# Keys and values of both wide layers computed ahead; score banks in a ring of three; reads in pieces of four heads

## The chip, the cores and the metric

One core of a Trainium2 chip. The metric is the device time of the program in microseconds (us); lower is better. TensorE (PE) multiplies matrices into PSUM (eight banks of 512 f32 per partition), VectorE (DVE) and ScalarE (ACT) read PSUM and work on SBUF, GpSimd (POOL) works on SBUF, and SyncE (SP) issues all DMAs of this kernel, in program order. Engines run their own instruction lists in order and meet through semaphores.

## What is computed

Five layers over x and a context ctx_2048, both (4, 256, 256) in f32: B = 4 batches of S = 256 tokens of C = 256 channels. Layer 0 is a masked attention with 16 heads, layer 1 an RWKV block, layer 2 grouped-query attention with 32 heads of 8, and the last has two cross attentions with 16 heads of 128 (here the wide layers) and an MLP. The change touches what the last one does with the context:

```
def _cross_attention(q_in, kv_in, wq, bq, wk, bk, wv, bv, wo, bo, bias_k, bias_v):
    qh = (q_in @ wq + bq).reshape(b, q_len, H, K)        # H = 16, K = 128
    kh = (kv_in @ wk + bk).reshape(b, t, H, K)
    vh = (kv_in @ wv + bv).reshape(b, t, H, K)
    kh = concatenate([kh, bias_k]); vh = concatenate([vh, bias_v])
    logits = einsum('bqhk,bthk->bhqt', qh, kh) / sqrt(K)
    ctx = einsum('bhqt,bthk->bqhk', softmax(logits), vh).reshape(b, q_len, H * K)
    return ctx @ wo + bo
x = x + _cross_attention(layernorm1(x), ctx_2048, wq1, ...)
x = x + _cross_attention(layernorm2(x), ctx_2048, wq2, ...)
```

Keys and values of both depend on ctx_2048 and the weights alone, not on x. The grouped-query layer computes softmax(q k' + mask) v for 4 query heads per key head.

## The kernel before

Six stages follow one another: small_attention(0), rwkv_block, stacked_attention (grouped-query), wide_attention(0), wide_attention(1), mlp. Each works batch by batch. At the end of a batch (in the grouped-query stage: once, at its end) the four compute engines meet and SP releases them (meet, lead, lines 288 to 303).

**Keys and values ahead, for the second wide layer only (KEPT = (1,), line 172).** 64 units, UNITS = B * HEADS3, run inside the RWKV stage. A unit is project_ahead (line 1414: two accumulating matmuls of 512 columns into one PSUM bank), copy_ahead (line 1429: ScalarE copies the bank into one half of ahead_out, after the store of unit u - 2 has landed) and store_ahead (line 1441: SP stores 256 KB into wide_values or wide_keys in device memory). load_kept (line 1454) reads a batch's keys and values back, 2 MB each, into one of two sets, kept[b % 2]. TensorE waits for both at the batch's start.

**First wide layer.** project_qk and project_values (from line 490) compute queries, keys and values of head h + 2 while head h is weighed, with all four weights of the layer in weights_a; fetch_k on ScalarE and fetch_qv on VectorE take them from banks J0 and J1. wide_attention (line 2064) has both ways, chosen by held = a in KEPT.

**Grouped-query stage (line 989).** Its loop is written out by hand: `for at in range(-LEAD2, LAST)`, -12 to 63, in the program of each engine. I call a round of it a turn; there are eight to a half batch (n = at // 8), i = at % 8, and two half batches to a batch of four. In a turn TensorE does transposed_scores(at) (two bf16 matmuls of 512 columns, into TT in even turns, OO in odd ones, two banks each), two fills (scores of later heads into S0 and S1, whose maxima VectorE takes), in odd turns the weighing (bank J1), and jobs by i, all through bank J0: queries and keys of the batch after next, transposes of maxima and results, output projection. VectorE adds the mask to the transposed scores and takes the maxima; in turns 2 and 6 of eight (BY_POOL) ScalarE copies the scores and POOL adds the mask. ScalarE takes the exponentials of the turn before and then serves the jobs.

SP's order in this stage is stacked_sp (line 966). At a batch's start it issues key_rows_sp and query_rows_sp for the next batch, 9 and 18 transfers from SBUF to SBUF of 64 KB or less each (lines 905 and 912), and between them and later the rows of maxima and one weight of the first wide layer per batch. The fill of turn 16b + 4 is the first to need the next batch's rows.

Of the kernel before, what the change touches and what calls it, by code (L numbers as in the profile page):

```python
# [14 lines left out]
P = 128  # L15
# [46 lines left out]
def build(nc, d, out):  # L62
    with ExitStack() as ctx:
# [25 lines left out]
        weights_a = sb("weights_a", [P, 4 * 4096])  # L89
# [67 lines left out]
        def wide_weights(region):  # L157
            q, k, v, o = (region[:, i * 4096:(i + 1) * 4096] for i in range(4))
            return (q.rearrange("p (k n) -> p k n", k=KC), k.rearrange("p (k n) -> p k n", k=KC),
                    v.rearrange("p (k n) -> p k n", k=KC), o.rearrange("p (h n) -> p h n", h=HEADS3))  # L160

        wide = [wide_weights(weights_a[:, :]),
                (early[:, 0:4096].rearrange("p (k n) -> p k n", k=KC), None, None,
                 early[:, 4096:8192].rearrange("p (h n) -> p h n", h=HEADS3))]


        def kept_set(region):
# [9 lines left out]
        wide_keys = nc.dram_tensor("wide_keys", [P, B, HEADS3, S], F32).ap()  # L177
        wide_values = nc.dram_tensor("wide_values", [P, B, TQ, HEADS3 * DIM3], F32).ap()
        fc1 = weights_a[:, 0:KC * FF].rearrange("p (k n) -> p k n", k=KC)
        fc2 = weights_a[:, KC * FF:KC * FF + FF // P * C].rearrange("p (m n) -> p m n", m=FF // P)  # L180
# [28 lines left out]
        start_all = sb("start_all", [P, B, KC * DIM1])  # L209
# [5 lines left out]
                   "mask0", "ctxT", "w0", "w1", "w2", "mask2T", "wide0", "wide1", "ahead", "fc")}  # L215
# [13 lines left out]
        kept_landed = [sem(f"kept_landed_{i}") for i in (0, 1)]  # L229
# [148 lines left out]
        def front_pool_ctx(layer, pool, b):  # L378
            if layer in (3, 4) and layer - 3 not in KEPT:
                pool.tensor_copy(aT[:, :, :], ctxT[:, :, bass.ds(b * S, S)]).then_inc(aT_ready, 1)  # L380

# [38 lines left out]
        def batches(eng, name, layer, main):  # L420

            if layer - 3 in KEPT:
# [69 lines left out]
        def project_qk(pe, a, g, h):  # L492

            wq, wk = wide[a][:2]
            if g >= 1:
                pe.wait_ge(q_ready, g)
                if a not in KEPT:
                    pe.wait_ge(k_ready, g)
            for o, (wt, src) in enumerate(((wq, hT),) if a in KEPT else ((wq, hT), (wk, aT))):
                for k in range(KC):  # L500
                    mm = pe.matmul(J0[:, o * S:(o + 1) * S], wt[:, k, h * P:(h + 1) * P], src[:, k, 0:S],  # L501
                                   start=(k == 0), stop=(k == KC - 1))
            mm.then_inc(qk_done, 1)

        def project_values(pe, a, g, h):

            if a in KEPT:
                return
            wv = wide[a][2]
            t = h % 2  # L510
            if t == 0 and g >= 2:
                pe.wait_ge(v_ready, g // 2)
            for k in range(KC):
                mm = pe.matmul(J1[:, t * S:(t + 1) * S], aT[:, k, t * P:(t + 1) * P],  # L514
                               wv[:, k, (h - t) * P:(h - t + 2) * P], start=(k == 0), stop=(k == KC - 1))
            if t == 1:
                mm.then_inc(v_done, 1)

        def project_head(pe, a, g, h):
            project_qk(pe, a, g, h)  # L520
            project_values(pe, a, g, h)

        def fetch_k(act, a, g, h):
            if a in KEPT:
                return
            act.wait_ge(qk_done, g + 1)
            act.wait_ge(q_ready, g + 1)
            act.activation(QK[:, h % 2, 1, S:T], head_cols(f"bias_k{a + 1}")[:, h:h + 1], ACT.Copy)
            act.activation(QK[:, h % 2, 1, 0:S], J0[:, S:2 * S], ACT.Identity,  # L529
                           bias=head_cols(f"bk{a + 1}")[:, h:h + 1]).then_inc(k_ready, 1)  # L530

        def fetch_qv(dve, a, g, h):
# [4 lines left out]
            if h % 2 == 1 and a not in KEPT:  # L537
                dve.wait_ge(v_done, g // 2 + 1)
                dve.tensor_copy((V, OT)[h // 2 % 2][:, :, :], two(J1)).then_inc(v_ready, 1)
# [10 lines left out]
        def bias_rows_pe(pe, a):  # L550

            pe.wait_ge(loaded[f"wide{a}"], 16 * (2 if a in KEPT else 4))
            pe.wait_ge(dm_ready, 3 * a + 3)
            for h in range(HEADS3):
                mm = pe.matmul(S0[0:17, 0:C], dm[:, h * 17:(h + 1) * 17], wide[a][3][:, h, :],
# [10 lines left out]
        def small_attention(layer):  # L566
# [179 lines left out]
            def pool_program(pool):  # L746
# [4 lines left out]
                def main(b, b_before, following, b_next):  # L751
# [3 lines left out]
                    front_pool_ctx(following, pool, b_next)  # L755
# [86 lines left out]


# [94 lines left out]
        BANKS2 = [TT, OO]  # L938
# [13 lines left out]
        def dve_sums(at):  # L952
# [1577 lines left out]
```

## Time and profile before

| | us |
|---|---|
| median of 3 runs (1547.28 to 1557.21) | 1552.07 |
| the profiled execution, its own time | 1550.53 |
| its span, first to last instruction | 1548.7 |

| engine | busy us | share of the span |
|---|---|---|
| TensorE matmuls | 1372.8 | 89% |
| TensorE weight loads | 984.2 | 64% |
| VectorE | 833.2 | 54% |
| ScalarE | 559.6 | 36% |
| GpSimd | 214.0 | 14% |

The granted TensorE clock was 0.929 of full speed (2.4 GHz) over the span. Stages by the trace: small attention to 232 us, RWKV to 527, grouped-query loop to 778 with a tail to 796.5, first wide layer to 1183.2, second to about 1480, MLP to 1549. The share of busy time is a mean over stages with different limits; a matmul's duration holds a latency after its columns, so back-to-back matmuls overlap in their durations, and the distance of their starts is the price. In the list of waits, "issue" is time in which an engine waited for nothing that the profile could name.

### The profile page before, as it was taken

The page shows a single profiled execution, that of the slowest core. Times are in us where ns is not written, and L with a number is a line of the kernel's source. Part 1 is how long each engine was busy: PE and PEld are TensorE (multiplying, and loading weights), DVE is VectorE, ACT ScalarE, POOL GpSimd, SP SyncE. Part 2 cuts the span into 40 slices and gives each one's busy share as a digit, 9 for nine tenths or more (in the row PEclk, how much of TensorE's full clock was granted, in tenths as well). Part 3 has the DMA queues.
Part 4 walks back from the last instruction along what each step waited for, and adds up shares of the span by engine and source line. Part 5 has one row for each costly group of instructions (what it writes and reads, how often), then busy time and mean ns, then how long its engine had stood idle before and what let it go on. Part 6 is the DMA issues. An engine that isn't in the chain of part 4 may idle for free. (4 is left out here: it accounts for less than half of the span.)

```text
span 1548.7 us, 19599 instructions
## 1 busy us (share of the span) xinstructions
PE 1372.8 (89%) x6501; PEld 984.2 (64%) x6512; DVE 833.2 (54%) x2394; ACT 559.6 (36%) x1467; POOL 214.0 (14%) x415
## 2 busy tenths in 40 slices
PE   4999989999998367687789999999999999999997
PEld 3776766566575222232268888787886777777776
DVE  2555547677574166687745355353552736455511
ACT  1444333433443124343534244242441424233322
POOL 2210211112122123142410000000000000000000
PEclk8999989999999657676799999999999999999999
DMA  9100001111202322422142000000004030300000
GB/s 317 51 1 0 1 8 41 68 69 48 96 24 74 77 33 64 93 30 66 55 141 78 1 0 0 0 0 0 1 1 154 10 109 1 109 1 1 1 1 27
DMA packets 53976, 71.62 MB, mean 46 GB/s; under 512 B 4136, under 2 KB 47112, under 8 KB 51720
## 3 DMA queue, kind: packets, MB, share of 16 engines
q1 hardware_dynamic: 53896, 70.62, 14.8%
q8 instruction: 42, 0.69, 0.2%
q14 instruction: 38, 0.31, 0.1%
HBM read 46.69 MB, written 17.83 MB: 42 GB/s over the span
## 5 line engine op out<-in xcount | busy, mean ns | idle before, releaser
L2192 ACT ACTIVATE PT<-TT 128x512 f32<-128x512 f32 x128 | 76.4, 597 | 219.9 <-PE TT L2105 131.7
L535 DVE TENSOR_SCALAR QK<-J,cols 128x256 f32<-128x256 f32 x128 | 61.8, 483 | 106.9 <-PE J L501 106.7
L729 ACT ACTIVATE probs<-masked,maxes 128x256 f32<-128x256 f32 x128 | 64.0, 501 | 111.2 <-DVE maxes L778 111.2
L2261 DVE COPY km<-TT 128x256 f32<-128x256 f32 x128 | 53.5, 418 | 72.3 <-PE TT L2118 72.3
L2227 POOL COPY On<-probs 128x2 f32<-128x2 f32 x128 | 24.2, 189 | 479.9 <-DVE probs L2255 479.9
L778 DVE CUSTOM_DVE_ANT_0 masked<-S,mask_b 128x256 f32<-128x256 f32 x128 | 49.3, 422 | 74.7 <-PE S L655 73.5
L2105 PE MATMUL TT<-ident,probs 128*128 128x128 f32 x512 | 79.2, 278 | 10.8 <-DVE probs L2255 10.8
L1304 DVE CUSTOM_DVE_ANT_0 mask_b<-S,early 128x256 f32<-128x256 f32 x128 | 48.8, 419 | 65.5 <-PE S L1002 47.6
L2255 DVE TENSOR_SCALAR probs<-probs,inv 128x257 f32<-128x257 f32 x256 | 79.0, 351 | 4.5
L2105 PEld LDWEIGHTS TT<-ident,probs 128*128 128x128 f32 x512 | 58.0, 142 | 35.2 <-DVE probs L2255 31.3
L2184 ACT ACTIVATE probs<-S,maxes 128x257 f32<-128x257 f32 x128 | 59.5, 473 | 57.2 <-DVE maxes L2247 56.8
L2247 DVE TENSOR_REDUCE maxes<-S 128x1 f32<-128x257 f32 x128 | 48.5, 420 | 37.3 <-PE S L2095 37.0
L501 PE MATMUL J<-hT,weights_a 128*128 128x256 f32 x256 | 66.5, 382 | 0.7 <-ACT QK L529 0.7
L501 PE MATMUL J<-hT,early 128*128 128x256 f32 x256 | 67.1, 385 | 0.0
L514 PE MATMUL J<-weights_a,aT 128*128 128x256 f32 x256 | 65.7, 379 | 0.0
L501 PE MATMUL J<-aT,weights_a 128*128 128x256 f32 x256 | 65.6, 378 | 0.0
L674 PEld LDWEIGHTS OO<-V,PT 128*128 128x128 f32 x512 | 62.9, 194 | 0.3
L674 PE MATMUL OO<-V,PT 128*128 128x16 f32 x512 | 62.7, 255 | 0.0
L2184 ACT ACTIVATE probs<-OO,maxes 128x257 f32<-128x257 f32 x128 | 59.4, 474 | 0.7
L2001 DVE TENSOR_TENSOR_SCAN early<-km,early 128x256 f32<-128x256 f32 x64 | 57.2, 935 | 2.4 <-issue 2.4
L1002 PE MATMUL S<-early,weights_a 72*128 72x256 bf16 x128 | 30.8, 359 | 30.6 <-DVE early L1304 15.4
L2124 PE MATMUL OO<-early,km 128*128 128x256 f32 x256 | 56.6, 379 | 0.0
(333 smaller groups left out, 3036.8 us busy)
## 6 DMA issues: line engine op xcount, KB each, us to landing
wide_values<-weights_a SPq DMA_DIRECT2D x32, 256.0 KB, 2.0
wide_keys<-weights_a SPq DMA_DIRECT2D x32, 256.0 KB, 2.1
weights_a<-in_L_xattn_wv SPq DMA_DIRECT2D x2, 2048.0 KB, 9.1
weights_a<-in_L_xattn_wk SPq DMA_DIRECT2D x2, 2048.0 KB, 11.2
early<-wide_keys SPq DMA_DIRECT2D x2, 2048.0 KB, 13.9
early<-wide_values SPq DMA_DIRECT2D x2, 2048.0 KB, 14.8
weights_a<-wide_keys SPq DMA_DIRECT2D x2, 2048.0 KB, 8.3
weights_a<-wide_values SPq DMA_DIRECT2D x2, 2048.0 KB, 12.7
```

The source lines that it names most:

```text
L501: mm = pe.matmul(J0[:, o * S:(o + 1) * S], wt[:, k, h * P:(h + 1) * P], src[:, k, 0:S], start=(k == 0), stop=(k == KC - 1))
L514: mm = pe.matmul(J1[:, t * S:(t + 1) * S], aT[:, k, t * P:(t + 1) * P], wv[:, k, (h - t) * P:(h - t + 2) * P], start=(k == 0), stop=(k == ...
L535: dve.tensor_scalar(QK[:, h % 2, 0, 0:S], J0[:, 0:S], head_cols(f"bq{a + 1}")[:, h:h + 1], scale, ALU.add, ALU.mult).then_inc(q_ready, 1)
L674: mm = pe.matmul(O_[qt][:, h * dim:(h + 1) * dim], PT[:, i % 2, (hh * TQ + st) * P:(hh * TQ + st + 1) * P], V[:, st, kv:kv + dim], start=( ...
L729: ins = act.activation(probs[:, i % 2, hh * S:(hh + 1) * S], masked[:, i % 2, hh * S:(hh + 1) * S], ACT.Exp, bias=maxes[:, qt, h:h + 1], s ...
L2001: ins = dve.tensor_tensor_scan(state[j % 2][:, half, 1:S + 1], wT[:, half, :], kv[j % 2][:, half, :], start[:, half, j:j + 1], ALU.mult, A ...
L2105: mm = pe.transpose(T0[:, st * S + qt * P:st * S + (qt + 1) * P], P_[h % 2][:, qt, st * P:(st + 1) * P], ident[:, :])
L2124: pe.matmul(O_[qt][:, 0:C], avT[:, h, qt * P:(qt + 1) * P], wo[:, h, :], start=(h == 0), stop=False)
L2184: ins = act.activation(P_[h % 2][:, qt, 0:T], L_[h % 2][qt][:, 0:T], ACT.Exp, bias=maxes[:, qt, h:h + 1], accum_out=sums[:, qt, h:h + 1])
L2192: act.activation(PT[:, h % 2, :], T0[:, :], ACT.Copy).then_inc(pt_ready, 1)
L2255: ins = dve.tensor_scalar(P_[h % 2][:, qt, :], P_[h % 2][:, qt, :], inv[:, qt, h:h + 1], None, ALU.mult)
L2261: dve.tensor_copy(avT[:, h, :], T1[:, 0:S]).then_inc(av_ready, 1)
```

## The change

Both wide layers now read back keys and values that are computed ahead. The 64 units of the first wide layer (numbers 64 to 127) run in the grouped-query stage, one in each of the turns -4 to 59, all through bank O1. To free that bank the transposed scores use a ring of three banks, T0, T1, O0, with a semaphore count for each half (e = 2 at, 2 at + 1), and mask additions and score copies are cut in two halves of 512. SP's order in that stage is written by turn, with one unit store in each. wide_attention loses the branch that isn't held, fetch_qv becomes fetch_q, fetch_k and the copies of ctxT go. load_kept reads in four pieces of four heads, each with its own semaphore. The wait for mask2T moves to turn 0. Weight regions move in weights_a and early; start_all is carved from early. The units' functions (project_ahead, copy_ahead, store_ahead) stay as they are but for the layer index. The core of the diff:

```diff
-        KEPT = (1,)
-        kept = [kept_set(early[:, 8192:]), kept_set(weights_a[:, 4096:])]
-        ahead_v = weights_a[:, 12288:16384].rearrange("p (k n) -> p k n", k=KC)
-        ahead_k = weights_a[:, 8192:12288].rearrange("p (k n) -> p k n", k=KC)
+        PIECE = 4
+        kept = [kept_set(weights_a[:, :]), kept_set(early[:, 8192:])]
+        ahead_v = [weights_a[:, i:i + 4096].rearrange("p (k n) -> p k n", k=KC) for i in (8192, 12288)]
+        ahead_k = [weights_a[:, i:i + 4096].rearrange("p (k n) -> p k n", k=KC) for i in (0, 8192)]
...
+        def load_kept(sp, a, b):
+            for piece, landed in enumerate(kept_landed[b % 2]):
+                first, last = piece * PIECE, (piece + 1) * PIECE
+                sp.dma_start(kept[b % 2][0][:, first:last, 0:S], wide_keys[a][:, b, first:last, :])\
+                    .then_inc(landed, 16)
+                sp.dma_start(kept[b % 2][1][:, :, first * P:last * P], wide_values[a][:, b, :, first * P:last * P])\
+                    .then_inc(landed, 16)
...
-        BANKS2 = [TT, OO]
+        RING2 = [T0, T1, O0]
+        FIRST_UNIT = -4
+        def unit_of(at):
+            return UNITS + at - FIRST_UNIT if 0 <= at - FIRST_UNIT < UNITS else None
...
+            for at in range(-LEAD2, LAST):
+                n, i = at // CHUNKS2, at % CHUNKS2
+                b = n // 2
+                if i == 0 and n % 2 == 0 and n >= 0 and b + 1 < B:
+                    if b > 0:
+                        sp.wait_ge(st_done, 4 * b * CHUNKS2)
+                    key_rows_sp(sp, b + 1, b + 1)
+                    query_rows_sp(sp, b + 1, b + 1)
+                if unit_of(at - 1) is not None:
+                    store_ahead(sp, unit_of(at - 1))
+                if i == 5 and 0 <= n + 1 < STEPS2:
+                    max_rows_sp(n + 1)
+                if at == 6:
+                    load_ahead("k")
+                if at == 38:
+                    sp.wait_ge(ahead_done, UNITS + 32)
+                    load_wide(0, "q")
+                if at == 54:
+                    sp.wait_ge(key_rows_landed, 16 * 9 * B)
+                    sp.wait_ge(query_rows_landed, 16 * 18 * B)
+                    sp.wait_ge(loaded["wide0"], 16)
+                    load_wide(0, "o")
+            wait_stored(sp, 0)
+            load_kept(sp, 0, 0)
...
                     for gg in range(2):
                         kv = 2 * (2 * gp + gg) + j
-                        mm = pe.matmul(BANKS2[at % 2][:, gg * 512:(gg + 1) * 512],
...
+                        e = 2 * at + gg
+                        if e >= 3 and on_pool((e - 3) // 2):
+                            pe.wait_ge(copied2, act_halves(e - 3))
+                        elif e >= 3:
+                            pe.wait_ge(sum_ready, dve_halves(e - 3))
+                        pe.matmul(RING2[e % 3][:, :], k_rows[b % 2][0:75, kv, kt * P:(kt + 1) * P],
...
                     both_jobs(n, i)
+                    if unit_of(at) is not None:
+                        u = unit_of(at)
+                        if u == UNITS:
+                            pe.wait_ge(loaded["ahead_v0"], 16)
+                        elif u == UNITS + UNITS // 2:
+                            pe.wait_ge(loaded["ahead_k0"], 16)
+                        pe.wait_ge(ahead_copied, u)
+                        project_ahead(pe, O1, u)
...
                     if i == 6 and n >= 1:
                         fetch_on(n - 1, J0)
+                    if unit_of(at - 1) is not None:
+                        copy_ahead(act, O1, unit_of(at - 1))
...
-                project_qk(pe, 0, 0, 0)
+                project_head(pe, 0, 0, 0)
...
-                project_values(pe, 0, 0, 0)
...
                     def logits(h):
                         if h >= AHEAD:
                             pe.wait_ge(q_ready, h - AHEAD + 1)
-                            if not held:
-                                pe.wait_ge(k_ready, h - AHEAD + 1)
                             pe.wait_ge(exp_ready, h - 1)
-                        keys = kept[b % 2][0][:, h, :] if held else QK[:, h % 2, 1, 0:T]
+                        if h % PIECE == 0:
+                            pe.wait_ge(kept_landed[b % 2][h // PIECE], 16 * 2 * (2 * a + b // 2 + 1))
...
-                elif i == 4:
+                elif i in (3, 4):
                     for b in range(B):
                         lead(sp, 1)
                         if b + 2 < B:
-                            load_kept(sp, b + 2)
+                            load_kept(sp, i - 3, b + 2)
+                        elif i == 3:
+                            load_kept(sp, 1, b + 2 - B)
```

## Rows read from the trace of the kernel before

**Rows 1.** Busy time by window: us, then PE, PEld, DVE, ACT, POOL busy (count), clock, DMA, GB/s

```profile
527.00:780.00 253.00, 179.06 (x808) 71.27 (x809) 172.08 (x624) 101.18 (x128) 79.66 (x112) 0.70 0.25 57
```

**Rows 2.** Waits of TensorE, 550 to 760 us: total us, times, longest

```profile
PE S L1002 <- issue: 27.0, 3, 12.1
...
PEld S L1002 <- DVE early L1304: 50.2, 64, 2.5
```

**Rows 3.** Busy time by window: batches of the two wide layers

```profile
796.70:892.40 95.70, 92.97 (x459) 79.36 (x459) 45.28 (x130) 34.80 (x115) 4.44 (x19) 1.00 0.25 89
...
1083.70:1183.20 99.50, 96.70 (x474) 79.23 (x474) 44.41 (x129) 34.05 (x112) 4.42 (x21) 1.00 0.00 1
...
1183.30:1258.50 75.20, 69.61 (x331) 55.13 (x331) 40.02 (x122) 25.90 (x83) 4.11 (x21) 0.97 0.23 85
1258.50:1332.50 74.00, 69.39 (x331) 54.72 (x331) 40.07 (x122) 25.90 (x83) 3.79 (x18) 0.98 0.16 58
1332.50:1405.60 73.10, 67.93 (x331) 53.65 (x331) 40.06 (x122) 25.91 (x83) 3.82 (x19) 1.00 0.16 58
```

**Rows 4.** Groups by line: busy us, mean ns, then idle before (keys, values of layer one)

```profile
L514 PE MATMUL J<-weights_a,aT 128*128 128x256 f32 x256 | 65.7, 379 | 0.0
L501 PE MATMUL J<-aT,weights_a 128*128 128x256 f32 x256 | 65.6, 378 | 0.0
```

**Rows 5.** Timeline, RWKV stage's end: start, us, engine, line, operation [idle before, releaser]

```profile
482.73 3.59 PE L1425 MATMUL S<-ctxT,weights_a 128*128 128x512 f32 x8
...
487.98 6.09 SPq L905 DMA_DIRECT2D early<-weights_a  x9
...
505.93 1.00 SPq L1450 DMA_DIRECT2D wide_keys<-weights_a  x2
...
514.50 0.69 ACT L1438 ACTIVATE weights_a<-S,cols 128x512 f32<-128x512 f32 x1 [14.21 <-DMA wide_keys<-weights_a]
```

**Rows 6.** Timeline, grouped-query stage: first row issue, end of wait, next row issue

```profile
559.60 5.92 SPq L905 DMA_DIRECT2D early<-weights_a  x9
...
586.67 1.01 PE L1002 MATMUL S<-early,km 72*128 72x256 bf16 x4 [12.12 <-issue]
...
617.86 6.00 SPq L905 DMA_DIRECT2D early<-weights_a  x9
```

**Rows 7.** Timeline of TensorE, grouped-query stage at full clock

```profile
652.46 1.06 PE L1032 MATMUL J<-early 128*32 128x512 f32 x8
...
655.29 0.60 PE L1018 MATMUL TT<-km,early 75*128 75x512 bf16 x2
655.72 0.60 PE L1002 MATMUL S<-early,weights_a 72*128 72x256 bf16 x4
```

**Rows 8.** Timeline of ScalarE in turns 1 and 2 of an odd half batch

```profile
605.12 0.58 ACT L1181 ACTIVATE QT<-J 128x512 f32<-128x512 f32 x1
605.60 1.01 ACT L1169 ACTIVATE masked<-TT 128x1024 f32<-128x1024 f32 x1
606.50 1.05 ACT L1164 ACTIVATE early<-PT 128x1024 f32<-128x1024 f32 x1
607.96 1.57 ACT L879 ACTIVATE weights_a<-J,bq_scaled 128x256 f32<-128x256 f32 x4 [0.40 <-PE J L317]
```

**Rows 9.** Groups by line: VectorE operations on PSUM of 512 and 1024 elements

```profile
L788 DVE COPY PT<-TT 128x512 f32<-128x512 f32 x64 | 43.9, 687 | 10.6 <-PE TT L663 10.6
L1315 DVE TENSOR_TENSOR PT<-OO,early 128x1024 f32<-128x1024 f32 x32 | 39.1, 1221 | 6.6 <-ACT early L1164 4.1 <-PE OO L1018 2.5
```

**Rows 10.** Timeline of TensorE at the grouped-query stage's end

```profile
778.48 1.07 PE L1032 MATMUL J<-early 128*32 128x512 f32 x8 [1.50 <-ACT early L1164]
...
784.90 1.02 PE L501 MATMUL J<-aT,weights_a 128*128 128x256 f32 x4
785.76 1.03 PE L514 MATMUL J<-weights_a,aT 128*128 128x256 f32 x4
```

**Rows 11.** Busy time by window, after the first wait of the grouped-query stage

```profile
590.00:618.00 28.00, 23.93 (x124) 9.46 (x116) 21.47 (x87) 15.60 (x22) 11.34 (x16) 0.83 0.21 77
```

More of the change, by code:

```diff
@@ L228, in build @@
         ahead_stored = [sem(f"ahead_stored_{i}") for i in (0, 1)]
-        kept_landed = [sem(f"kept_landed_{i}") for i in (0, 1)]
+        kept_landed = [[sem(f"kept_landed_{i}_{p}") for p in range(HEADS3 // PIECE)] for i in (0, 1)]
         kept_bias = sem("kept_bias")
@@ L490, in build, with project_head, fetch_q @@
         logits_done = step("logits_done")
-        def project_qk(pe, a, g, h):
-            wq, wk = wide[a][:2]
+        def project_head(pe, a, g, h):
             if g >= 1:
                 pe.wait_ge(q_ready, g)
[L497 to L502, printed above, removed]
-            mm.then_inc(qk_done, 1)
[L505 to L532, printed above, removed]
+            for k in range(KC):
+                mm = pe.matmul(J0[:, 0:S], wide[a][0][:, k, h * P:(h + 1) * P], hT[:, k, 0:S],
+                               start=(k == 0), stop=(k == KC - 1))
+            mm.then_inc(qk_done, 1)
+        def fetch_q(dve, a, g, h):
             scale = float(DIM3) ** -0.5
@@ L838, in small_attention, with unit, project_ahead @@
             programs["dve"].append(dve_program)
+        UNITS = B * HEADS3
+        def unit(u):
+            a, n = 1 - u // UNITS, u % UNITS
+            if n < UNITS // 2:
+                return a, n // 8, n // 4 % TQ, n % 4, None, None
+            return a, None, None, None, n % (UNITS // 2) // 2, n % 2
+        def project_ahead(pe, bank_, u):
+            a, b, t, quarter, h, pair = unit(u)
+            for k in range(KC):
+                if h is None:
+                    mm = pe.matmul(bank_[:, :], ctxT[:, k, b * S + t * P:b * S + (t + 1) * P],
+                                   ahead_v[a][:, k, quarter * 512:quarter * 512 + 512],
+                                   start=(k == 0), stop=(k == KC - 1))
+                else:
+                    mm = pe.matmul(bank_[:, :], ahead_k[a][:, k, h * P:(h + 1) * P],
+                                   ctxT[:, k, pair * 512:pair * 512 + 512], start=(k == 0), stop=(k == KC - 1))
+            mm.then_inc(ahead_done, 1)
@@ new lines, in copy_ahead @@
+        def copy_ahead(act, bank_, u):
+            a, h = unit(u)[0], unit(u)[4]
+            act.wait_ge(ahead_done, u + 1)
+            if u >= 2:
+                act.wait_ge(ahead_stored[u % 2], 16 * (u // 2))
+            if h is None:
+                act.activation(ahead_out[:, u % 2, :], bank_[:, :], ACT.Copy).then_inc(ahead_copied, 1)
+            else:
+                act.activation(ahead_out[:, u % 2, :], bank_[:, :], ACT.Identity,
+                               bias=head_cols(f"bk{a + 1}")[:, h:h + 1]).then_inc(ahead_copied, 1)
@@ L950, in on_pool, with dve_halves, act_halves @@
             return at % CHUNKS2 in BY_POOL
-        def dve_sums(at):
-            return sum(not on_pool(c) for c in range(at + 1))
+        def dve_halves(e):
+            return sum(not on_pool(c // 2) for c in range(e + 1))
+        def act_halves(e):
+            return sum(on_pool(c // 2) for c in range(e + 1))
         def pool_sums(at):
@@ L2110, in weigh @@
                         pe.wait_ge(pt_ready, h + 1)
-                        if h >= AHEAD and not held:
-                            pe.wait_ge(v_ready, h // 2)
                         if h >= 1:
@@ L2264, in fetch_ahead @@
                         dve.wait_ge(logits_done, h + 1)
[L2265 to L2267 removed]
+                        fetch_q(dve, a, h, h + AHEAD)
                     maxima(0)
```

219 lines of the change are left out of this document (69 added, 150 removed).

## The prediction

> **What bounds the kernel now.** I began with the busy times by stage. In the grouped-query stage TensorE has 179 us of work in 253 us and a mean granted clock of 0.70 [rows 1]. There is free time in it, and part of its work is only long because the clock is half. The waits of that stretch say what it waits for: VectorE's maxima most of the time, and three times, 27 us in all, something the profile calls issue [rows 2]. Then the batches of the two wide layers side by side. A batch of the first takes 95.7 us with TensorE busy for 93.0, a batch of the second, whose keys and values are read back from memory, takes 73.1 to 75.2 us with 68 to 70 busy [rows 3]. So the first wide layer is bound by TensorE, and the work the change takes out lies on its path.
>
> **First wide layer: what is removed.** Its key and value projections are two groups of 65.6 and 65.7 us [rows 4], 131 us in all, but 131 is not the gain: with them gone the layer has the second layer's program, where ScalarE and VectorE waits show. So I price it by that layer: 75.2 + 74.0 + 73.1, and for the last batch 74.0 plus the 3.8 us by which the last batch before exceeds the others (the bias rows of the next layer), 77.8. Sum 300.1 against 386.5 (796.7 to 1183.2) [rows 3]: **-86.4 us**. Loop code becomes straight code, as the second layer's is, so the price has that in it. Pieces of four heads let TensorE begin on a quarter of a read; all these reads are issued a batch ahead and have 73 us for 4 MB, so the piece waits cost and give nothing. The first read is issued after the last unit is stored, four chunks and an 18 us tail before it is needed. At the stage's end four projections (head 0 and 1, keys and values) leave the path, about 0.86 us each [rows 10]: **-3.4 us**. Sure terms: -89.8.
>
> **Grouped-query stage: what is added.** 64 units go in, one at the end of each chunk's turn from -4 to 59. A unit on TensorE is 1.8 us (eight records, two units, 3.59) [rows 5]. On ScalarE it is a 512-wide copy, 0.6 to 0.7 us [rows 5, 8]; on SP one store. VectorE's mask additions are cut in two: one of 1024 takes 1.22 us, a 512-wide PSUM read 0.69 [rows 9], so at most 0.16 x 48 = 8 us on an engine that has about 30% free [rows 1]; I take 0 on the path. The stage no longer waits for the mask at its start (about 4 us), and four units before chunk 0 lengthen those turns by about as much: 0.
>
> The price hangs on one thing: all units use one bank, O1. Before unit u TensorE waits for the copy of unit u-1, and ScalarE has that copy last in its turn, behind the exponentials and behind every copy of this turn's TensorE results. So in each turn TensorE stands still until ScalarE is through. With clock 1.0: scores 0.43 and fills about 0.47, the weighing every second turn 1.0 [rows 7]. Turn by turn, within the eight of a half batch:
> - turns 0 and 4: 0.9 + 1.8, copy just in time: 2.75.
> - turn 1: weighing ends at 1.9, the copy of its result (0.58 [rows 8]) at 2.65, unit copy at 3.25, unit: 5.1.
> - turns 2 and 6 are those whose mask POOL adds. ScalarE copies the scores until 1.5, then the exponentials (1.05 [rows 8]) until 2.5, then the unit copy: 3.2 + 1.8 = 5.0. In turn 6 one more copy: 5.4.
> - turn 3: 1.9 + 0.5 + 1.8 = 4.2. Turn 5: maxima transposed and copied first: 5.15. Turn 7: 3.7, or 5.5 with the output projection (even half batches).
> An odd half batch is thus 34.0 us, an even one 35.9, against 31 in which twelve turns ran before (586.67 to 617.86, [rows 6]). Where the next batch's queries are prepared (half batches 1 and 3), turn 0 gains 1.85, turn 1 1.7, turn 2 1.8 (the four query copies, 1.57 [rows 8], lie ahead of the unit copy): 39.4.
>
> **The queue it is moved past.** SP issues key and query rows at the start of three batches, 27 transfers. Before, from 559.60 on; TensorE goes on for four turns and then waits for them until 586.67, 27 us later [rows 6]. After, SP must issue these ahead of unit stores that ScalarE's double buffer needs. What that does stands in the trace once, at the end of the RWKV stage: rows issued at 487.98, the next stores only from 505.93, and ScalarE waits 14.2 us for a store until 514.50 [rows 5], 26.5 us after the rows began. In the changed stage SP starts about where it did before; unit copies of turns 0 and 1 still find free halves, that of turn 2 doesn't. TensorE then stops at turn 2's unit instead of at turn 4's fills, and all other engines behind it. SP's start is about 560.3, as before. Release 26.5 us after it, then a copy (0.6) and a unit at half clock (3.6): turn 3 starts at 560.3 + 26.5 + 4.2 = 591.
>
> Dates of the loop. Turns 3 to 7: 20.3 (half batch 0), then 39.4: 650.7. SP starts again 2.7 before that (it waits for the turn-15 copy), 648.0 + 30.7 = 678.7; then 23.0 + 39.4: 741.1; SP at 738.4, 769.1; then 23.0 + 34.0: 826.2. Last batch: 35.9, then four turns with units 17.0 and four without 12.3: 891.4. Before, the loop ended at about 777, just ahead of the last weighing [rows 10]. **+114 us.**
>
> **The clock.** In the stretch after the first stop the clock was 0.83 with TensorE busy for 23.9 of 28 us [rows 11]; the new turns leave about a quarter of each free, in pieces of 1 to 2.4 us, and a mean of 0.88 would cost about 20 us. Bounds: 0 (never below full) and 25. I take 6, since a turn in which ScalarE sets the pace hides part of a slower start.
> The Trainium skill (TensorE: Matmul & The Clock Gate, What's actually happening) says that activity lifts the gate and idleness brings it back; if a denser stage meant the full clock outside the three stops, this term would be 0 and the time 1576. This trace shows 0.83 even between the stops, so it doesn't settle it.
>
> **Sum.** 1548.7 + 114 + 6 - 86.4 - 3.4 = 1578.9. The profiled execution's own time is 1550.5 (span plus 1.8) and the median 1552.1, 3.4 above the span, so **1582 us**.
>
> **Rivals.**
> 1. Faster: the copies don't set the pace, TensorE's work does. Mechanism: ScalarE is only busy for 101 of 253 us [rows 1]; if its copy of u-1 always ends before TensorE gets to the unit, turns are 2.7 and 3.7 plus jobs, and the same dates (591, 637, 665, 713, 741, 786, 838) give +61 instead of +114, at full clock 1523 us. It takes over if less than 0.3 us of each wait survives; it is against the ScalarE rows, where score copy and exponentials alone take 1.95 us from the end of the scores [rows 8].
> 2. The stores don't wait for the rows' landing, only for SP's issue. Then release is at 17.9 + 0.4 + 2 = 20.3 us, TensorE gets to turn 4's fills, which wait for the rows in any case: 6.5 to 7.5 us less, three times: 1560. In [rows 5] the wait ended 8.6 us after the first of the next stores was issued at 505.93, and speaks against it. The Trainium skill (DMA: Bandwidth & Descriptors, Queues, rings and completion order) says that completion isn't first in, first out for an issuing engine, which would allow a store to overtake.
> 3. The stage keeps its clock of 0.7. Then TensorE's part of the some 54 turns outside the stops (3.3 us each, 180 us) is up to 40% longer instead of 3%. Taking half to two thirds of that as seen: +35 to +50 on 1576, so 1611 to 1626.
> 4. The change doesn't do what it says: the wide layer doesn't get to the second layer's 74 us, since reads of 4 MB per batch are late. Against: the second layer has the same reads, and its batches vary by 2.1 us only [rows 3]. 5 us at most, inside the range.
>
> **Chances.** Forecast with its neighbours (1567 to 1605): 0.45. Rival 1, and cases near it, below 1536: 0.15. Rival 2, and between the two (half of the copy waits survive, 1552): 0.25. Rival 3: 0.15. A measurement of this kernel can tell about 1% (15.5 us) from no change. So faster 0.15, within 1% 0.25, slower 0.60. The range reaches from the upper part of rival 1 to the lower part of rival 3: 1530 to 1612; the forecast alone has 1562 to 1602.
>
> **What would show it.** (a) Batches of the first wide layer of 73 to 78 us; if it stays above 80, term one is wrong. (b) In the loop, waits of TensorE for ScalarE's ahead copies of 1 to 2.4 us in turns 1, 2, 5 and 6, some 50 us in all; if they are below 15, rival 1. (c) Three waits of ScalarE for a store, each some 12 to 16 us, in place of TensorE's three of 27 us in all; if they end some 20 us after the first row issue, rival 2. (d) A grouped-query stage about 110 us longer than before; a granted clock of 0.8 to 0.9 outside the stops, 0.5 in them. What would make the sum wrong most is (b): it carries about 53 us, more than the distance to no change.

## The result and the profile after

| | before | after |
|---|---|---|
| median of 4 runs each, us | 1554.49 (1547.28 to 1557.21) | 1575.01 (1570.46 to 1575.62) |
| ratio after to before, 95% interval | | 1.014 (1.0101 to 1.018) |
| the profiled execution, its own time | 1550.53 | 1570.46 |
| its span | 1548.7 | 1568.6 |
| granted TensorE clock over the span | 0.929 | 0.951 |

The change makes the kernel 1.4% slower, 20.5 us by the medians and 19.9 us between the two profiled executions, whose traces are read below. The forecast was 1582 us and slower.

Where the 19.9 us are: the first wide layer (its first GpSimd instruction) starts at 909.77 instead of 796.72, +113.05. Its four batches, to 1209.05, take 299.3 us against 386.5: -87.3. What follows takes 359.5 instead of 365.4: -5.9.

The first wide layer, by window (us, then PE, PEld, DVE, ACT, POOL busy with counts, clock, DMA share, GB/s); the fifth row is the first batch of the second wide layer:

```profile
909.70:982.80 73.10, 67.41 (x331) 53.17 (x331) 40.06 (x122) 25.89 (x83) 4.11 (x20) 1.00 0.33 116
982.80:1056.60 73.80, 69.15 (x331) 54.24 (x331) 39.96 (x122) 25.90 (x83) 3.81 (x19) 0.98 0.17 58
1056.60:1129.10 72.50, 67.31 (x331) 53.07 (x331) 40.05 (x122) 25.90 (x83) 3.80 (x18) 1.00 0.18 59
1129.10:1209.00 79.90, 75.98 (x362) 57.21 (x362) 40.06 (x122) 26.27 (x84) 4.44 (x21) 0.98 0.16 53
1209.00:1282.10 73.10, 67.43 (x331) 53.21 (x331) 40.04 (x122) 25.90 (x83) 4.11 (x21) 1.00 0.25 87
```

The rows answer to [rows 3]: 459 matmuls a batch have become 331, as in the second layer, and 95.7 us have become 73. Only the batch that ends the layer is longer.

The grouped-query stage, first its loop without the edges, then the stretch after its first stop:

```profile
562.00:890.00 328.00, 234.51 (x954) 100.25 (x955) 153.48 (x577) 130.66 (x190) 65.83 (x86) 0.90 0.30 83
592.00:664.00 72.00, 59.42 (x257) 25.79 (x255) 38.24 (x153) 32.23 (x50) 15.29 (x24) 0.97 0.27 87
```

TensorE's clock in this stage was 0.70 [rows 1] and is 0.90, though TensorE is still idle for 93 of 328 us. What it waits for there (waits of TensorE, 562 to 890 us: total us, times, longest):

```profile
PE OO L817 <- ACT weights_a L832: 54.5, 16, 18.7
PE OO L821 <- ACT weights_a L834: 38.1, 18, 12.3
```

L817 and L821 are project_ahead, L832 and L834 copy_ahead. Both rows together are 92.6 us, nearly all of its idle time: before, the maxima and the rows were the releasers [rows 2]; now it is one ScalarE copy. Of the 92.6, the three stops are 18.7, 14.9 and 12.3, or 46; the other 47 are in ordinary turns. In the stops ScalarE itself waits for the store of the unit before last (waits of ScalarE, same stretch):

```profile
ACT weights_a L832 <- DMA wide_values<-weights_a: 31.1, 2, 17.4
...
ACT weights_a L834 <- DMA wide_keys<-weights_a: 10.9, 1, 10.9
```

SP's timeline shows what those stores stood behind: the 27 row transfers, which take SP 17.8 us to issue.

```profile
562.41 5.93 SPq L924 DMA_DIRECT2D early<-weights_a  x9
568.39 11.78 SPq L931 DMA_DIRECT2D km<-weights_a  x18
580.53 22.97 SPq L842 DMA_DIRECT2D wide_values<-weights_a  x6
```

Then TensorE's timeline: the end of the stop, and two ordinary waits, in turns 5 and 6 of the half batch.

```profile
589.99 3.62 PE L817 MATMUL OO<-weights_a,ctxT 128*128 128x512 f32 x4 [18.70 <-ACT weights_a L832]
...
603.21 1.98 PE L817 MATMUL OO<-weights_a,ctxT 128*128 128x512 f32 x4 [0.95 <-ACT weights_a L832]
...
608.08 1.98 PE L817 MATMUL OO<-weights_a,ctxT 128*128 128x512 f32 x4 [2.01 <-ACT weights_a L832]
```

And ScalarE's timeline in turn 6, up to the copy that ends the last of these waits:

```profile
605.51 1.08 ACT L1211 ACTIVATE masked<-TT 128x512 f32<-128x512 f32 x2 [2.35 <-PE TT L1055]
606.48 1.06 ACT L1205 ACTIVATE early<-PT 128x1024 f32<-128x1024 f32 x1
607.42 0.60 ACT L832 ACTIVATE weights_a<-OO 128x512 f32<-128x512 f32 x1
```

Read it against TensorE's rows. The matmuls of the unit before ended about 605.2. Its bank could have been emptied from then on; ScalarE stood idle until 605.51, then took the scores of turn 6 and the exponentials of turn 5, and got to the copy at 607.42. TensorE began the next unit at 608.08, straight after it. ScalarE isn't busy (130.7 of 328 us); the copy has the wrong place in its order.

### The profile page after: what moved, and what is told of

It is laid out like the page before. It is cut to its first block, busy times and chain, and to the rows that moved or that the text cites. A ratio compares the mean times of both kernels' runs of the same rounds, so it can differ in the third digit from the quotient of the medians.

```text
span 1568.6 us, 19076 instructions
## 1 busy us (share of the span) xinstructions
PE 1351.6 (86%) x6256; PEld 918.3 (59%) x6256; DVE 812.8 (52%) x2410; ACT 563.8 (36%) x1419; POOL 211.8 (14%) x413
## 3 DMA queue, kind: packets, MB, share of 16 engines
q1 hardware_dynamic: 83976, 104.18, 20.8%
## 4 chain that ended last, share of the span: by engine, by line
PE 71%; ACT 7%; DVE 7%; SPq 6%; issue 4%; DMA 2%; POOL 1%; DVEq 0%; ACTq 0%; POOLq 0%
PE OO L2107 7%; PE TT L2101 5%; PE OO L821 4%; PE J L491 4%; PE S L615 4%; PE OO L817 4%; PE OO L634 3%; PE TT L2092 3%; PE S L2082 3%; SPq L931 3%; PE J L315 3%; ACT probs L2161 3%; PE OO L2082 2%; PE TT L623 2%; PE J L821 2%
## 5 line engine op out<-in xcount | busy, mean ns | idle before, releaser
L817 PE MATMUL OO<-weights_a,ctxT 128*128 128x512 f32 x136 | 72.3, 658 | 58.3 <-ACT weights_a L832 55.4
L821 PE MATMUL OO<-ctxT,weights_a 128*128 128x512 f32 x136 | 73.2, 664 | 41.3 <-ACT weights_a L834 38.1
L2092 PEld LDWEIGHTS TT<-ident,probs 128*128 128x128 f32 x512 | 54.8, 140 | 47.6 <-DVE probs L2220 47.5
L2101 PE MATMUL TT<-PT,early 128*128 128x256 f32 x256 | 71.0, 400 | 5.5 <-ACT PT L2169 5.5
L2101 PE MATMUL TT<-PT,weights_a 128*128 128x256 f32 x256 | 71.0, 400 | 5.5 <-ACT PT L2169 5.5
L817 PEld LDWEIGHTS OO<-weights_a,ctxT 128*128 128x128 f32 x136 | 24.5, 200 | 86.6 <-ACT weights_a L832 61.5
L1359 DVE TENSOR_TENSOR PT<-TT,early 128x512 f32<-128x512 f32 x43 | 28.6, 686 | 76.1 <-PE TT L1055 58.9
L821 PEld LDWEIGHTS OO<-ctxT,weights_a 128*128 128x128 f32 x136 | 24.9, 202 | 71.7 <-ACT weights_a L834 46.9
L2212 DVE TENSOR_REDUCE maxes<-S 128x1 f32<-128x257 f32 x128 | 48.4, 420 | 27.9 <-PE S L2082 27.6
```

Source lines behind the costliest of these rows:

```text
L817: mm = pe.matmul(bank_[:, :], ctxT[:, k, b * S + t * P:b * S + (t + 1) * P], ahead_v[a][:, k, quarter * 512:quarter * 512 + 512], start=(k ...
L821: mm = pe.matmul(bank_[:, :], ahead_k[a][:, k, h * P:(h + 1) * P], ctxT[:, k, pair * 512:pair * 512 + 512], start=(k == 0), stop=(k == KC ...
L2092: mm = pe.transpose(T0[:, st * S + qt * P:st * S + (qt + 1) * P], P_[h % 2][:, qt, st * P:(st + 1) * P], ident[:, :])
L2101: mm = pe.matmul(T1[:, 0:S], kept[b % 2][1][:, st, h * P:(h + 1) * P], PT[:, h % 2, st * S:(st + 1) * S], start=(st == 0), stop=(st == TQ ...
```

## The experiments

**Theory.** The units cost more than TensorE's work for them in two ways. (1) One bank, emptied by a copy that ScalarE has last in its turn, makes TensorE and ScalarE take turns: about 50 us. (2) SP issues 27 row transfers ahead of stores, and the stores' landing stops ScalarE and with it TensorE: 46 us, of which some 27 were there before as waits for the rows. **Rivals:** the price is TensorE's work and clock (then the place of the copy doesn't matter); the stops are the landing of the rows themselves; the ring of three, the halved operations or the pieces cost or give something.

The ratios below are to the kernel before as measured beside each run (medians 1548.32 to 1551.08 us). Differences from the changed kernel are differences of ratios, its own being 1.014 with an interval of 1.0101 to 1.018: some 6 us either way. So where I can I set the traces beside them, by the start of the first wide layer, 909.77 in the changed kernel.

### The whole price of the units

Without the 64 units of the grouped-query stage (no projection, copy, store or load of their weights, and both layers read the second layer's data). In TensorE's, ScalarE's and SP's loop:

```diff
-                    if unit_of(at) is not None:
+                    if False:
...
-                    if unit_of(at - 1) is not None:
-                        copy_ahead(act, O1, unit_of(at - 1))
...
-                if unit_of(at - 1) is not None:
-                    store_ahead(sp, unit_of(at - 1))
```

> The changed kernel without the 64 units in the grouped-query stage (no projections, copies, stores and weight loads for them; the first wide layer reads the second's keys and values instead, so its numbers are not the reference's). My theory: all of the 113 us that the stage grew by are the units and what they wait for; the ring of three banks and the halved mask additions cost nothing. The stage returns to its length before, the first wide layer stays at 299 us: 1550.5 - 87.3 - 5.9 = 1457 us. Rival: ring and halves cost VectorE and the score chain up to 8 us and show in turns: 1465 us or more.

Measured: 1455.07 us, 0.939 of before (0.9348 to 0.9431). The first wide layer begins at 792.50, 4.2 us ahead of before. The stage, by window:

```profile
562.00:792.50 230.50, 169.23 (x772) 67.56 (x770) 152.42 (x569) 95.90 (x134) 72.05 (x93) 0.73 0.26 56
```

So the ring, the halves, the pieces and the new SP order cost nothing that can be seen, the clock stays at 0.73 without the units, and they are the whole of it: 1.014 - 0.939 = 0.075 of the time before, 116 us. That is what the forecast had (114 in the loop). It is also, by chance, what TensorE alone works on them at full clock (64 x 1.8 = 115), which by itself would speak for TensorE's work as the price. The next runs decide.

### The stores

The units are computed and copied, but not stored (both layers read the second layer's data): ScalarE waits for no store, SP only for the copy.

```diff
-            if u >= 2:
+            if 2 <= u < UNITS + 2:
                 act.wait_ge(ahead_stored[u % 2], 16 * (u // 2))
...
-                    store_ahead(sp, unit_of(at - 1))
+                    sp.wait_ge(ahead_copied, unit_of(at - 1) + 1)
```

> The changed kernel with its units computed and copied but not stored (the first wide layer reads the second's keys and values, so its numbers are not the reference's); ScalarE no longer waits for stores. My theory: the three long waits of ScalarE for a store behind the row transfers (17.4, 13.7 and 10.9 us) go, but TensorE now stops at turn 4's fills, which need the rows 27 us after their first issue: 6 to 7 us less for each, 1550 us. Rival: the store waits are the whole cost of the stops: 42 us less, 1528 us.

Measured: 1550.36 us, 1.0006 of before (0.9989 to 1.0024), 0.013 or some 21 us below the changed kernel; the first wide layer from 889.73, 20.0 us earlier. TensorE's waits (562 to 890 us):

```profile
PE OO L821 <- ACT weights_a L834: 27.1, 18, 2.6
PE OO L817 <- ACT weights_a L832: 23.2, 16, 2.1
PE S L1040 <- issue: 18.0, 3, 9.6
```

The stops have gone from the copies and are back, smaller, at the fills, which wait for the rows: 9.6, 5.7 and 2.7 us instead of 18.7, 14.9 and 12.3. What remains of the copy waits, all in ordinary turns, is 27.1 + 23.2 = 50.3 us, in 34 pieces of at most 2.6. So (2) is worth about 20 us beyond the wait for the rows, and (1) stands by itself.

### The place of the copy

The copy moves from the end of ScalarE's turn to its beginning, nothing else:

```diff
                 for at in range(-LEAD2, LAST):
                     n, i = at // CHUNKS2, at % CHUNKS2
+                    if unit_of(at - 1) is not None:
+                        copy_ahead(act, O1, unit_of(at - 1))
                     if at >= 0 and on_pool(at):
                         copy_scores(at)
...
-                    if unit_of(at - 1) is not None:
-                        copy_ahead(act, O1, unit_of(at - 1))
                 exponents(LAST - 1)
```

> One edit: ScalarE copies unit u-1 as the first thing of its turn, not the last. My theory (the copy's place in ScalarE's order sets the pace): of the 93 us that TensorE waits for these copies, the 46 us outside the three stops nearly all go: 1525 us. Rival (TensorE's or ScalarE's work is the bound, the waits are only where it shows): exponentials, copies and jobs come 0.6 us later in each turn, TensorE waits for them in the same place: 1565 to 1575 us.

Measured: 1518.37 us, 0.9804 (0.9784 to 0.9824), the first wide layer from 854.15. Waits of TensorE (562 to 836 us):

```profile
PE OO L817 <- ACT weights_a L832: 34.8, 2, 18.9
PE OO L821 <- ACT weights_a L834: 14.6, 4, 13.6
```

and ScalarE's timeline in the same turn 6 as above:

```profile
603.59 0.60 ACT L832 ACTIVATE weights_a<-OO 128x512 f32<-128x512 f32 x1 [1.34 <-PE OO L817]
604.09 1.08 ACT L1211 ACTIVATE masked<-TT 128x512 f32<-128x512 f32 x2
605.04 1.07 ACT L1205 ACTIVATE early<-PT 128x1024 f32<-128x1024 f32 x1
```

The same three operations in another order. The copy runs while TensorE is at the next turn's scores and fills, and the 34 waits have become 6: the three stops, 48.4 us, and three with 1.0 us in all. Same work for every engine, 55.6 us less by the traces (1.014 - 0.980 = 0.034 is 52): the price of (1) is the order, not the work.

The waits themselves are 43 of the 55.6 (92.6 less 49.4). Another 3 are in the turns ahead of turn 0, and part of the rest is the clock. In the last batch of the changed kernel two units after such waits ran at half the clock (turn 54 first, then turn 58); with the copy first the unit of turn 54 doesn't:

```profile
856.80 3.78 PE L821 MATMUL OO<-ctxT,weights_a 128*128 128x512 f32 x4 [2.60 <-ACT weights_a L834]
...
877.29 3.78 PE L821 MATMUL OO<-ctxT,weights_a 128*128 128x512 f32 x4 [2.54 <-ACT weights_a L834]
```

```profile
809.09 1.98 PE L821 MATMUL OO<-ctxT,weights_a 128*128 128x512 f32 x4
```

The granted clock was 0.78 from 853 to 884 us in the changed kernel and 1.00 from 807 to 826 us here; turns 54 and 58 took 6.99 and 6.71 us, here 2.77 and 2.76. Such a fall needn't come with the waits: with the copy last, the run without stores above went through the same two turns in 5.23 and 4.96 us, and in the run with portions below the two units took 1.98 us after the same waits of 2.60 and 2.54.

### Two banks for the units

The transposed scores get a ring of two (T0, T1), and the units take O0 and O1 in turn, so that TensorE waits for the copy of unit u - 2. The copy stays last.

```diff
-        RING2 = [T0, T1, O0]
+        RING2 = [T0, T1]
+        BANKS_AHEAD = [O0, O1]
...
-                        if e >= 3 and on_pool((e - 3) // 2):
-                            pe.wait_ge(copied2, act_halves(e - 3))
+                        if e >= 2 and on_pool((e - 2) // 2):
+                            pe.wait_ge(copied2, act_halves(e - 2))
...
-                        pe.wait_ge(ahead_copied, u)
-                        project_ahead(pe, O1, u)
+                        pe.wait_ge(ahead_copied, u if u == UNITS else u - 1)
+                        project_ahead(pe, BANKS_AHEAD[u % 2], u)
```

> One edit: scores in a ring of two banks (T0, T1), units in turn through O0 and O1, ScalarE's order as in the changed kernel. My theory: unit u waits for the copy of u-2, which is long done, so TensorE waits for no copy outside the stops; the price is that scores of half e wait for half e-2, which VectorE has done in time but ScalarE (turns 2 and 6) may not: 1525 to 1535 us. Rival (ScalarE's turn is the pace however many banks there are): 1565 to 1575 us.

Measured: 1504.28 us, 0.972 (0.9695 to 0.9745). Waits of TensorE (562 to 818 us), then the stage by window:

```profile
PE OO L817 <- ACT weights_a L832: 29.8, 2, 15.9
PE OO L821 <- ACT weights_a L834: 10.1, 2, 9.6
```

```profile
562.00:836.00 274.00, 228.72 (x1016) 102.80 (x1014) 155.74 (x577) 130.34 (x196) 72.25 (x93) 0.92 0.39 114
```

Below both kernels, and 21 us below the lower end of what I expected. With a second bank TensorE also gets one turn further before each stop, and the stops are 15.9, 13.8 and 9.6 us, 9 us less than with the copy first; by the traces the first wide layer starts 17.3 us earlier than there (836.88 and 854.15). My expectation took rival 1's price from the prediction, +61 in the loop; the stage is shorter by 909.8 - 836.9 = 73 us, so with the three stops still in it the loop costs +43 over before. A ring of two is enough for the transposed scores: TensorE's waits for their banks are 0.8 and 0.6 us in all in this trace.

### The queue

SP issues the 27 transfers in three portions of 9, in turns 0, 1 and 2, with the turn's unit store ahead of each:

```diff
                 if i == 0 and n % 2 == 0 and n >= 0 and b + 1 < B:
...
-                    key_rows_sp(sp, b + 1, b + 1)
-                    query_rows_sp(sp, b + 1, b + 1)
                 if unit_of(at - 1) is not None:
                     store_ahead(sp, unit_of(at - 1))
+                if i in (0, 1, 2) and n % 2 == 0 and n >= 0 and b + 1 < B:
+                    if i == 0:
+                        key_rows_sp(sp, b + 1, b + 1)
+                    else:
+                        query_rows_sp(sp, b + 1, b + 1, (i - 1,))
```

> One edit: SP issues the 27 key and query rows in three parts of 9 (turns 0, 1 and 2 of the batch), each behind that turn's unit store. My theory: no store stands behind more than 9 row transfers, ScalarE gets through turn 2, and TensorE stops at turn 4's fills, as in the kernel without stores (1550): 1.001 of the kernel before, 0.987 of the changed one, about 20 us less. Rival: rows and stores share the same DMA time, so rows land as much later as stores land earlier, and nothing is gained: 1.010 to 1.018 of the kernel before.

Measured: 1556.99 us, 1.0045 (1.0027 to 1.0063), so 1.014 - 1.0045 is some 15 us, three quarters of the 20 expected; the first wide layer from 893.64, 16.1 us earlier. Waits of TensorE (562 to 890 us):

```profile
PE S L1041 <- issue: 29.0, 3, 11.4
PE OO L821 <- ACT weights_a L834: 27.1, 18, 2.6
PE OO L817 <- ACT weights_a L832: 23.2, 16, 2.1
```

The stops at the copies are gone and the old wait for the rows is back, 29.0 us; it was 27.0 [rows 2], and 18.0 where there were no stores. With stores in between, SP starts the rows about 3.5 us later (566.41 instead of 562.91), and TensorE resumes at 591.37 instead of 589.04, though it begins turn 4 at nearly the same time (579.40 and 578.88). The three waits are 11 us longer than without stores, but the stage is only 3.9 us longer (893.64 and 889.73). Some 5 us came back in turns 37 and 38: without stores they took 8.94 and 6.95 us, with units of 3.76 and 3.67 us at half the clock (0.60 from 752 to 772.5 us), and here 5.38 and 5.23.

### Both, the best version

Two banks for the units and the rows in portions, both edits as above.

> Both edits together, two banks for the units and SP's rows in three parts. If the two causes are separate they add: 0.972 - 0.013 = 0.959 of the kernel before, about 1485 us. If the turns, now shorter, reach turn 4 before the rows do and by as much as was won, the spread is worth nothing here: 0.970 or more.

Measured: 1495.54 us (1494.59 to 1497.64), 0.9658 (0.9642 to 0.9675). With no work left out it is 3.4% faster than before and the fastest version here, together with the one below that the measurement can't tell from it. It lies between my two cases, 0.959 for separate causes and 0.970 for none. Waits of TensorE (562 to 836 us) and the stretch after the first stop by window:

```profile
PE S L1042 <- issue: 33.7, 3, 12.8
```

```profile
592.00:629.00 37.00, 37.00 (x169) 17.12 (x168) 24.64 (x102) 23.45 (x39) 13.31 (x16) 1.00 0.35 130
```

37.00 us busy of 37.00 at clock 1.00: here TensorE's own work is the bound at last, and the only wait of size left is the one for the rows, 12.8, 11.2 and 9.6 us. It is larger than the 29.0 us of the portions alone: turn 4 begins 12.4 us after turn 0 instead of 14.2, and the rows land no sooner after SP's first issue (24.7 us, 561.16 to 585.83, and 25.0 there). That is why the portions, 15 us by themselves, give less here. How much is uncertain: 0.972 - 0.966 = 0.006 is about 9 us, but the runs with two banks alone lie between 1497.61 and 1509.38, and the two traces differ by 2.4 us (first wide layer from 836.88 and 834.44).

### Turns 2 and 6

GpSimd's part goes to VectorE, so ScalarE has no score copies in turns 2 and 6:

```diff
-        BY_POOL = (2, 6)
+        BY_POOL = ()
```

> One edit to the changed kernel: VectorE adds the mask in all turns, ScalarE copies no scores (BY_POOL empty). It tests the price of turns 2 and 6. My theory: there the score copies (1.1 us) stand ahead of the unit copy while TensorE waits; without them 16 turns are 1.1 to 2 us shorter: 18 to 30 us less, 0.995 to 1.002 of the kernel before. Rival: VectorE, with 16 more additions of 1.3 us, becomes the pace: no gain, 1.010 or more.

Measured: 1548.62 us, 0.9991 (0.9973 to 1.0009): 23 us less than the changed kernel. Waits of TensorE (562 to 890 us):

```profile
PE OO L817 <- ACT weights_a L832: 50.1, 15, 18.7
PE OO L821 <- ACT weights_a L834: 26.4, 16, 11.8
```

76.5 instead of 92.6, and the first wide layer from 888.40, 21.4 us earlier. The prediction's rule for a turn is right in another setting: take two of ScalarE's operations out of the chain before the copy, and the turn gets shorter though VectorE has more to do. Turns 6, 14 and 42, for example, took 2.67, 4.04 and 2.76 us instead of 4.87, 5.14 and 5.94. Two turns got longer, 10 and 26 (8.42 and 8.35 instead of 7.58 and 6.73): there the four query copies stand ahead of the unit copy in any case, the waits stay at 2.14 and 2.15 us, and the units after them ran at half the clock (3.68 and 3.60 us). If the order were indifferent, the edit could only have cost. Added to the best version, where the chain is gone, the same edit should give nothing:

> Two banks for the units, SP's rows in three parts, and VectorE adds the mask in all turns. With two banks TensorE waits for no copy outside the stops, so the score copies on ScalarE that cost 24 us with one bank should cost nothing here: no gain, 0.964 to 0.968 of the kernel before, as with POOL; if it gains 5 us or more, something of ScalarE's order was still on the path. A loss would say that VectorE, which then has some 168 us of work in 256, sets turns.

Measured: 1496.29 us, 0.9642 (0.9617 to 0.9666), whose interval overlaps that of 0.9658. Nothing.

### The pieces

Reads of all sixteen heads at once, as before the change:

```diff
-        PIECE = 4
+        PIECE = 16
```

> One edit to the changed kernel: kept keys and values are read whole (one piece of 16 heads) instead of in four. I had priced the pieces at nothing, and the second wide layer with the MLP came out 5.9 us shorter in the profiled run than before. If pieces did that: 4 to 6 us more, 1.017 to 1.018 of the kernel before. If it was the clock of those stretches (0.97 to 0.98 before, 1.00 after in two of them), no change: 1.014.

Measured: 1570.34 us, 1.0141 (1.0124 to 1.0158), the first wide layer 905.40 to 1204.78, 299.4 us. With pieces it is 299.3. They cost and give nothing.

## Why the prediction was right

Two terms of opposite sign, both near what was measured; and since the difference is small beside either, each is judged alone.

- **First wide layer, -86.4: measured -87.3.** Pricing it by the second layer's batches instead of by the 131 us of removed matmuls [rows 4] is what made this right; by those 131 the kernel would have been forecast 15 us faster than before.
- **The stage's end, -3.4: measured -3.0.** The last weighing moved from 778.48 [rows 10] to 894.97 and waits there 1.89 instead of 1.50 us, so the loop ends about 893.1 instead of 777; from there to the wide layer it is 16.7 instead of 19.7 us. The run without units has its wide layer 4.2 us earlier, in keeping.
- **The loop, +114 plus 6 for the clock: measured +116.** By turns, from the starts of the transposed scores: turn 3 of the first half batch 3.78 (forecast 4.2), turn 4 2.67 (2.75), turn 5 5.13 (5.15), turn 6 4.87 (5.4), turn 7 3.78 (3.7), and later 5.05 for a turn 1 (5.1) and 2.68 for a turn 0 (2.75). The two half batches with query preparation took 40.5 and 39.1 (39.4), the odd one without 35.7 (34.0). So the chain of ScalarE was priced rightly, and what a half batch took more shows where the 6 of the clock were meant to be: units of 2.86, 3.01, 3.78 and 3.78 us in turns 9, 42, 54 and 58 instead of 1.98.
- **Luck inside that term.** The sum of the last batch, 65.2 forecast and 64.3 measured, is right by two errors. The end of the loop without units, from turn 60 on, took 7.3 us instead of 12.3; turns 48 to 59 took 57.0 instead of 52.9, though their fills end with turn 51: the clock was down in turns 54, 55 and 58. And the prices of turns 3 to 7 in the first half batch add up to 20.8 us or more, the dates use 20.3, and 20.2 is what they took. Turn 0 began at 563.90, 2.3 us later than before (561.57), where I had set the four units ahead of it against the mask at 0.
- **The stops.** SP began the rows at 562.41, 651.69 and 741.51; forecast 560.3 (the rows of before have 559.60 [rows 6]), 648.0 and 738.4, so 2 to 4 us early. ScalarE was released 26.9, 26.4 and 23.7 us after; forecast 26.5. Turn 3 began at 593.45 against 591. Taking the one place in the trace of before where a store stood behind rows [rows 5] as the size of it was right to half a microsecond in two of three cases; the third is unexplained, and no run shows how much of it is the order of issue and how much the rows' own traffic, since none sends the stores another way. The run without stores shows that this is a wait for the stores, and the portions that it can be traded for the old wait.
- **The clock, 0.88 assumed: measured 0.97, 1.00 and 0.92 between the stops and 0.90 over the stage.** This step was too low. The stretch after the first wait had 0.83 with TensorE busy for 23.9 of 28 us [rows 11]; the changed one has 0.97 with 59.4 of 72 (83% against 85%). So the busy share of a stretch did not tell its clock here. The rule of the Trainium skill (TensorE: Matmul & The Clock Gate, What's actually happening) on which the alternative of 1576 rested, that activity lifts the gate and idleness brings it back, is what these rows agree with between the stops; after the stops they show units of 3.62, 3.62 and 3.78 us instead of 1.8 to 2. The rows don't show which of the short waits cost clock: after waits of 2.60 and 2.54 us in turns 54 and 58 the unit took 3.78 (1.98 after the same waits in the run with portions), after one of 2.15 in turn 10 it took 1.98, and after 2.14 in the same turn of the run with BY_POOL empty 3.68. The error of the step was small in time because the turns were bound by ScalarE, whose work doesn't lengthen with it.
- **The sum.** Span 1578.9 forecast, 1568.6 measured in the profiled execution and 1573.1 to 1573.7 in the others. Of the 10.3, 3.5 are the stage (116.6 with clock and end, 113.05 measured), 0.9 the layer, and 5.9 lie behind it, in the second wide layer and the MLP, for which I forecast no change. The pieces are not their cause. The clock of those stretches was 0.98 to 1.00 against 0.97 to 1.00 [rows 3]; that this is the cause isn't shown, and 5.9 us is less than the 9.9 between the runs of before. In the traces of the changed kernel and its nine variants this part took 359.6 to 363.5 us, so 4 of the 5.9 can be chance of the execution read; all ten are below the one trace of before, 365.4, and whether some 2 us are the change's is open.

**The rivals.** Rival 1 (TensorE's work sets the pace) is refuted for this kernel by moving the copy alone, which took away the 47 us of ordinary waits. But its price, +61 and 1523 us, was too high. The run with two banks is that case, stops included, and is at 1504, with a loop of +43 (its last weighing is at 822.09 after a wait of 1.88). Its half batches date the error: turn 16 began at 631.3 (rival 1 had 637), turn 32 at 706.8 (713), turn 48 at 774.0 (786), and the loop ended at 820.2 (838). The first 6 us are the turn that fits in ahead of the stop, 6 more arise in the third batch, whose stop was the shortest, and 6 in the last sixteen turns, which are lighter than I counted: 46.2 us instead of 52, since the fills end with turn 51. Rival 2 (stores overtake the rows) would have the release at 20.3 us; it was at 23.7 to 26.9. Rival 3 (clock stays 0.7) holds only where the units are absent, 0.73. Rival 4 didn't occur: 72.5 to 73.8 us a batch.

**The checks named ahead.** (a) Batches 73 to 78: 72.5 to 73.8, and 79.9 for the window that has the next layer's start in it. (b) Some 50 us of copy waits in turns 1, 2, 5 and 6: 47, and 50.3 where the stops are absent; single ones 0.95 to 2.6 but for three of 0.25 to 0.34, expected 1 to 2.4. (c) Three ScalarE waits of 12 to 16 us: 17.4, 13.6 and 10.9. (d) The stage 110 us longer: 113; the clock outside the stops was above the 0.8 to 0.9 named, and in the first stop (572 to 589 us) 0.52, as named.

## What to carry to other kernels

When one engine fills a single PSUM bank and another empties it, look where the emptying stands in the second engine's order: last in its turn it cost 52 us more here than first, and two banks saved 14 us beyond that by the medians (17 by the traces), with the same work for every engine. Work moved into a stage with free time is priced by the chain it adds there, not by its busy time: the same 115 us of matmuls cost 116 us in the kernel as changed and 0.966 - 0.939 = 0.027, 42 us, in the best version. And when stores share a queue with a burst of transfers, date the burst's last landing: here the stores right behind it were through 26.9 us after its first issue, the burst itself after 26.1 where nothing followed. Issuing it in portions took away the wait for the stores and brought back the wait for the burst.

## What was not expected of the hardware

- Transfers from SBUF to SBUF, 27 in a row (9 of 32 KB, 18 of 64 KB), took 0.66 us each to issue (5.93 for 9, 11.78 for 18), and the last had landed 8.4 us after the last issue where nothing followed (issue ends 580.66, TensorE goes on at 589.04), 5.9 us after where stores lay between the portions (585.51 and 591.37). The stores of 256 KB right behind them released ScalarE 8.8 us after the first of them was issued (580.53 and 589.34).
- A stage with more work in it ran at a higher granted clock: 0.73 with no units (TensorE busy for 73% of the stretch), 0.90 with them (71%), 0.92 with two banks (83%). The first two have nearly the same busy share; the first has three waits for the rows, 31.7 us, and 28 for VectorE, 14.2 us, the second three stops of 46 us and 47 us in waits of at most 2.6. Which of that makes the difference wasn't tried, and the busy times themselves hold the longer matmuls of the lower clock.
